# Writing out the loop over pairs of heads in a fused attention, mixture and linear-attention kernel

### What does this kernel compute?

```python
q, k, v = x @ Wq, x @ Wk, x @ Wv               # per head, x is [4, 512, 256]
def step((mem, z), (qq, kk, vv)):              # 8 segments, one after the other
    scores   = where(causal, qq @ kk.T / sqrt(DK), -inf)
    att_dot  = softmax(scores) @ vv
    att_mem  = (elu(qq) + 1) @ mem / ((elu(qq) + 1) @ z)
    sigma_k  = elu(kk) + 1
    delta    = vv - sigma_k @ mem / (sigma_k @ z)
    mem, z   = mem + sigma_k.T @ delta, z + sigma_k.sum(tokens)
    att      = beta * att_mem + (1 - beta) * att_dot
    return att @ Wo
x = x + layernorm(attention(layernorm(x)))
x = x + layernorm(moe(layernorm(x)))           # 8 experts, top 1, and a shared expert
x = x + layernorm(linear_attention(layernorm(x)))
x = x + layernorm(layernorm(x) @ (weight * scale).T + bias)
```

### What does the change do?

The loop is replaced by a Python loop over all bodies, on every engine and on the queue of weight loads. The instructions that do work and their order on each engine stay; jumps, register arithmetic and register operands go, and each wait compares with a constant.

```diff
@@ -56,36 +56,28 @@
                 bank[name] = BANKS[at]
                 turn[n, name] = used[BANKS[at]]
                 used[BANKS[at]] += 1
-    return bank, turn, [BANKS.count(k) for k in range(4)]
+    return bank, turn
 
 
 class Body:
 
-    BANK, TURN, USES = plan_banks()
-
-    def __init__(self, first, loop=None):
-        self.first, self.loop = first, loop
+    BANK, TURN = plan_banks()
+
+    def __init__(self, first):
+        self.first = first
         self.par = first % 2
-        self.chain = loop is not None or 0 <= first < H
-        self.heads_on = loop is not None or first + 1 < H
-        self.tail = loop is not None or first >= 1
+        self.chain = 0 <= first < H
+        self.heads_on = first + 1 < H
+        self.tail = first >= 1
 
     def makes(self, name):
         return in_body(self.first, name)
 
     def count(self, per_body, c=0):
-
-        v = per_body * self.first + c
-        return v if self.loop is None else v + 2 * per_body * self.loop
+        return per_body * self.first + c
 
     def turn(self, name, back=0):
-
-        v = self.TURN[self.first - back, name]
-        if self.loop is None:
-            return v
-        uses = self.USES[self.BANK[name]]
-        assert v + uses == self.TURN[self.first - back + 1, name]
-        return v + 2 * uses * self.loop
+        return self.TURN[self.first - back, name]
 
 
 def sandwich(nc, dram, out):
@@ -363,22 +355,17 @@
             x = x.rearrange("p (j x) -> p j x", j=NJ)
             return x if qk else x.rearrange("p j (a c) -> p j a c", a=2)
 
-        def bodies(eng, body):
-
-            body(Body(-1))
-            body(Body(0))
-            with eng.Fori(0, (H - 2) // 2) as turn:
-                body(Body(1, turn))
-                body(Body(2, turn))
-            body(Body(H - 1))
-            body(Body(H))
+        def bodies(body):
+
+            for n in range(-1, H + 1):
+                body(Body(n))
 
 
         @block.sync
         def _(sp):
             def load_w(g, par):
                 for c in range(3):
-                    sp.dma_start(wqkv[:, par, c], w_v[c][:, :, ds(g * DK, DK)]).then_inc(w_loaded[par], 16)
+                    sp.dma_start(wqkv[:, par, c], w_v[c][:, :, g * DK:(g + 1) * DK]).then_inc(w_loaded[par], 16)
 
             for b in range(B):
                 sp.dma_start(xin[:, b], x_v[b]).then_inc(loaded_x[b], 16)
@@ -398,9 +385,8 @@
                 sp.wait_ge(proj_done, g - 1)
                 load_w(g, par)
 
-            with sp.Fori(0, (H - 2) // 2) as turn:
-                load_next(turn * 2 + 2, 0)
-                load_next(turn * 2 + 3, 1)
+            for h in range(2, H):
+                load_next(h, h % 2)
 
 
 
@@ -503,7 +489,7 @@
                 plus_one(n, "k", 3)
                 plus_one(n, "q", 3)
 
-            bodies(pool, body)
+            bodies(body)
 
             groups = [0]
...
-                h = n.first + 1 if n.loop is None else n.first + 1 + 2 * n.loop
+                h = n.first + 1
...
-                dve.tensor_tensor(vb[:, 1 - n.par, g, :, 0:DK], w, bB[:, ds(h * P, P)].unsqueeze(1).to_broadcast([P, NJ, P]),
+                dve.tensor_tensor(vb[:, 1 - n.par, g, :, 0:DK], w, bB[:, h * P:(h + 1) * P].unsqueeze(1).to_broadcast([P, NJ, P]),
...
-                g = n.first - 1 if n.loop is None else n.first - 1 + 2 * n.loop
-                ins = act.copy(Y[:, ds(g, 1), :].rearrange("p a d -> p (a d)"), work[n.BANK[name]][:, 0:D])
+                g = n.first - 1
+                ins = act.copy(Y[:, g], work[n.BANK[name]][:, 0:D])
...
-                if not (isinstance(v, int) and v == 0):
+                if v:
                     pe.wait_ge(freed[k], v)
...
-                return 48 * k if n.loop is None else 48 * k + 48 * n.loop
+                return 48 * k
...
-            bodies(pe, body)
+            bodies(body)
```

More of the change, by code:

```diff
@@ L734, in body @@
                 sigmas(n, "q", 3)
-            bodies(dve, body)
+            bodies(body)
             dve.wait_ge(freed[Body.BANK["Wo", 0]], Body(H - 1).turn(("Wo", 0)) + 1)
@@ L1185, in body @@
                 from_memory(n, 7)
-            bodies(act, body)
+            bodies(body)
             act.copy(rowmax[:, 0], rowmax[:, 1]).then_inc(attn_done, 1)
```

### What does the profiler show before the change?

One profiled execution on the slowest core, in us unless ns is written; L12 is line 12 of the kernel. 1 busy time (PEld: TensorE's weight loads), 2 busy tenths in 40 slices (PEclk: granted clock), 3 DMA queues, 4 the chain that ended last, 5 costly groups with the idle time before them and its releaser, 6 DMA issues.

```text
span 1293.7 us, 22628 instructions
## 1 busy us (share of the span) xinstructions
PE 1193.0 (92%) x7444; PEld 888.3 (69%) x7445; DVE 759.0 (59%) x2122; ACT 609.8 (47%) x1479; POOL 224.7 (17%) x247
## 2 busy tenths in 40 slices
PE   5999999999999999999999999986999999987884
PEld 3677787777877887678777688775655555654543
DVE  5675764767666676576665666849511111285687
ACT  3565754756556566475565655742222222322010
POOL 4211110111111111111111111103130000521111
PEclk9999999999999999999999999987799999988998
DMA  8000000000000000000000000115811110211012
GB/s 280 13 6 8 14 2 14 13 1 14 1 13 14 1 14 1 14 13 1 15 5 9 15 1 1 29 37 199 301 66 45 45 41 32 73 42 58 0 33 65
DMA packets 44219, 50.13 MB, mean 39 GB/s; under 512 B 3448, under 2 KB 39936, under 8 KB 44000
## 3 DMA queue, kind: packets, MB, share of 16 engines
q1 hardware_dynamic: 41488, 41.57, 9.8%
q0 software_dynamic: 2640, 7.21, 1.7%
HBM read 36.45 MB, written 12.32 MB: 38 GB/s over the span
## 4 chain that ended last, share of the span: by engine, by line
PE 81%; DVE 7%; issue 5%; POOL 3%; ACT 2%; DMA 2%; SPq 0%; POOLq 0%; ACTq 0%; DVEq 0%
PE work L1358 18%; PE work L1440 9%; PE work L1605 9%; PE work L1373 9%; PE readp L1455 7%; PE memp L1477 6%; PE work L1418 5%; PE memp L1626 4%; PE work L1396 3%; PE work L1385 2%; PE work L1406 2%; PE work L1428 2%; PE memp L1751 1%; POOL Y L556 1%; DVE arena L753 1%
## 5 line engine op out<-in xcount | busy, mean ns | idle before, releaser
L1358 PE MATMUL work<-arena,wqkv 128*128 128x512 f32 x512 | 252.0, 617 | 15.2 <-issue 14.0
L493 POOL TENSOR_TENSOR arena<-arena,ones_s 128x512 f32<-128x512 f32 x128 | 132.5, 1042 | 681.0 <-ACT arena L1065 562.5
L1097 ACT COPY mem<-memp 128x258 f32<-128x258 f32 x224 | 73.0, 378 | 181.9 <-PE memp L1477 134.9
L1086 ACT ACTIVATE arena<-readp,rden 64x128 f32<-64x128 f32 x448 | 138.3, 357 | 41.2 <-DVE rden L634 36.6
L1605 PE MATMUL work<-arena 128*128 (+1 forms) x312 | 147.0, 615 | 7.1 <-ACT arena L1217 6.3
L1358 PEld LDWEIGHTS work<-arena,wqkv 128*128 128x128 f32 x512 | 88.8, 193 | 89.6 <-issue 80.2
L640 DVE SCALAR_TENSOR_TENSOR delta<-readp,rden,arena 64x128 f32<-64x128 f32 x384 | 134.5, 350 | 9.6
L1455 PEld LDWEIGHTS readp<-mem,arena 128*128 128x128 f32 x896 | 114.8, 193 | 31.3 <-issue 28.7
L634 DVE RECIPROCAL rden<-readp 128x2 f32<-128x2 f32 x224 | 38.0, 170 | 154.7 <-PE readp L1455 149.9
L823 DVE TENSOR_TENSOR arena<-arena,work 128x512 f32<-128x512 f32 x39 | 26.8, 687 | 168.9 <-ACT arena L1226 168.9
L1373 PE MATMUL work<-wqkv,arena 128*128 128x128 f32 x1024 | 124.9, 275 | 0.0
(11 more groups left out here) (165 smaller groups left out, 1664.2 us busy)
## 6 DMA issues: line engine op xcount, KB each, us to landing
arena<-in_L_ffn_w_gate_up_dram SPq DMA_DIRECT2D x8, 1024.0 KB, 14.2
arena<-in_L_ffn_w_down_dram SPq DMA_DIRECT2D x8, 512.0 KB, 12.4
arena<-rows_by_expert SPq DMA_DIRECT2D x23, 128.0 KB, 2.0
outputs_by_expert<-arena POOLq DMA_DIRECT2D x23, 128.0 KB, 2.0
arena<-in_L_attn_x_dram SPq DMA_DIRECT2D x4, 512.0 KB, 6.0
wqkv<-in_L_attn_Wq_dram SPq DMA_DIRECT2D x16, 128.0 KB, 2.5
wqkv<-in_L_attn_Wk_dram SPq DMA_DIRECT2D x16, 128.0 KB, 2.7
wqkv<-in_L_attn_Wv_dram SPq DMA_DIRECT2D x16, 128.0 KB, 2.9
```

Of the source, the lines that this page charges most:

```text
L493: pool.tensor_tensor(plus1[:, qk], raw[:, qk, g], ones_s[:].to_broadcast([P, S]), ALU.add).then_inc(plus1_done[c], 1)
L1086: ins = act.activation(fromm[o, g % 2, jj + p], readp[r][o, p, 0:DK], ACT.Copy, scale=rden[o, i % 2, b:b + 1])
L1358: ins = pe.matmul(w[:], wqkv[:, m, qk, x], xT[:, x, g], start=(x == 0), stop=(x == DC - 1))
```

### What were the times without the change?

| what | value |
|---|---|
| median of 3 executions | 1294.73 us (1294.21 to 1296.16) |
| the profiled execution, its own time | 1295.68 us |
| its span in the profile | 1293.7 us |
| PE busy (share of the span) | 1193.0 us (92%) |
| DVE busy | 759.0 us (59%) |
| ACT busy | 609.8 us (47%) |
| POOL busy | 224.7 us (17%) |
| PE in the chain that ended last | 81%; "issue" 5% |
| instruction queue q8 | 74 packets, 1.21 MB, 0.4% of 16 DMA engines |

### What did the forecast say?

The prediction took TensorE to bound the attention. From 1294.7 us it took off 22.1 us for six backward jumps, with nothing for constant waits or the part behind the attention, giving 1272.6 us, range 1269 to 1279 us.

### Faster or slower?

Change in run time: -1.7%.

The written-out kernel takes 1274.43 us, median of four executions (1270.39 to 1275.16), against 1295.42 us before (1294.21 to 1296.16), where one more execution of the kernel before has joined the three above. The ratio is 0.9830, with a 95% interval of 0.9813 to 0.9847: 21.0 us, or 1.6%, faster. The forecast was 1272.6 us.

The account below looks back on a forecast made before the run.

Parts of the forecast that it names:

- TensorE bounds the attention: Attention, 107.2 to 158.5 us: TensorE busy all 51.30 us, so shortening its own stream there shortens the kernel.
- a jump costs more than its idle time: TensorE's six backward jumps in the attention loop: 22.1 us, 3.7 us each, against 14.0 us of idle time.
- constants in the waits bring nothing: Waits in the attention bodies: constants bring nothing more, since TensorE has no gaps inside a straight body.
- straight code has no stalls of its own: Written-out attention bodies: only instructions to fetch are added; bodies ahead of the loop already ran at the looped pace.
- The rival that was forecast: All fourteen bodies: TensorE outruns fetch, eight more stalls at 3.7 us, about 1324 us; slower by over 0.2% had chance 0.04.
- the part behind the attention only starts earlier: Behind the attention: this part only starts earlier, with no gain or loss of its own.

Follow-up runs that it names:

- loops of 51 and 77 KB: Two of six two-turn loops of extra TensorE matmuls (200 and 300 a turn) added to the written-out kernel; 2345.62 us, against 2340.86 us with the matmuls unlooped.

### Why was the prediction right?

The main cause of the gain is TensorE's own six backward jumps, one at each repeat of the seven-turn loop: behind each of them TensorE had to fetch instructions again and stood idle meanwhile, 14.0 us in all, and 22.1 us with what followed. With TensorE alone written out the kernel took 1272.74 us against 1293.82 us, and with every engine but TensorE written out 1294.01 us.

- That TensorE bounds the attention, so that time taken from it shortens the kernel, held. It was busy for 51.30 us of 51.30 us in a stretch without a jump, and after the change for 200.00 us of 200.00 us between 400 and 600 us.
- That a jump costs more than its idle time, 3.7 us each and 22.1 us in all, held for the profiled execution it was read from. The twelve bodies across the six jumps went from 637.34 to 615.27 us, 22.07 us less. With only two jumps left (four bodies in a turn) they took 622.58 us, 3.65 us for each jump. It is no fixed price: in the profiled execution of the kernel with every engine but TensorE written out the six jumps cost 17.7 us, with 11.4 us of idle time and the clock at 1.00 behind all of them.
- The parts of the 22.1 us, as distances between starts in the two traces, summed over the six jumps: from the last product of a turn to the first projection of the next 15.0 us more than without a jump (0.90 us there), of which 14.0 us are the idle time; from that projection to the memory update 3.5 us more (1.81 us there), 3.1 us of it in the first and the third turn, whose first four matmul records took 3.26 and 3.57 us at a granted clock of 0.60 and 0.62, a mean between its two levels of 1.2 and 2.4 GHz; and from the update to the next projection 3.7 us more (0.64 us there), most of it a second pause inside the update. The prediction had only the total, and named neither the second pause nor the clock.
- That constants in the waits bring nothing held: bodies with register waits inside a turn take 51.27 us like those without.
- That straight code has no stalls of its own held: every written-out body takes 51.27 us. The rival that was forecast, a slower kernel because straight code outruns instruction fetch, had it the wrong way round, as the loop moved 74 packets of instructions for TensorE, and the straight program 58.
- That the part behind the attention only starts earlier was the weakest term. In the profiled executions 1.5 us were given back, about as much as the last output projection took longer, 9.10 us at a granted clock of 0.81 instead of 7.48 us at 1.00. Two other kernels with TensorE written out ran this projection at 1.00, and the kernel with all but TensorE written out took 9.10 us for it with TensorE's loop kept, so this comes and goes with the execution and is no effect of the change.
- That the forecast of 1272.6 us came within 1.8 us of the measured 1274.4 us is in part luck. The written-out kernels ran between 1269.3 and 1275.2 us from one execution to the next, and thirteen executions of the kernel before between 1289.1 and 1298.7 us. The forecast also started from 1294.7 us, 0.7 us under the median it was compared with in the end.

What makes a jump cost was not in the prediction, and the runs showed two conditions that both have to hold. First, the turn must be too long to be still held: with 73 KB in TensorE's turn instead of 104 KB (work left out) the same jumps cost nothing, and from 178 to 716 us, over the last six turns, no instruction packet was moved. The Trainium skill, page "Runtime: NRT & Kernel Launch", section "Instruction fetch mechanics", says that fetch is sequential and that a taken branch to code outside the held window has to wait for a DMA; it gives TensorE 128 KiB in 16 KiB blocks. The trace agrees on the wait and on blocks of 16 KB. A turn of 104 KB, less than that size, was fetched again all the same; what the fetch takes beyond the turn may be why, see below. The window of two pages that the same section names for branches does not fit TensorE here, as loops of 51 and 77 KB, more than two blocks, were not fetched again; the bound for a turn lay between 77 and 104 KB. Second, TensorE must have too little work queued when it jumps. With 6.87 us of wait-free matmuls right ahead of the jump the instructions were fetched again, 75 packets, and the body across the jump was 58.14 us, exactly 51.27 + 6.87 us. The refetch is also seen in time: at each of the six jumps of the kernel before an instruction packet starts 0.2 to 0.7 us ahead of the idle time, and the first matmul follows 1.7 to 1.9 us after that packet has ended; with the extra matmuls the packets come while these still run. So the cost is the time of the refetch. What fills the 1.7 to 1.9 us between the packet's end and the first matmul stays open.

### What carries over to other kernels?

Look for idle time of the bounding engine that nothing releases and that comes once in each turn of a loop, and take the price from the distance between two equal operations with and without a jump between them: here 3.7 us, of which the idle time showed only 2.3 us. If there is any, unroll that engine alone; here writing out the others brought nothing. Where code must stay in a loop, keep the engine's turn short enough to be held (73 KB was held here, 104 KB was not), jump rarely, or place the jump where wait-free work is queued ahead of it.

### What did the runs show of the hardware?

- A backward jump of TensorE over a turn of 104 KB cost 2.6 to 4.3 us (twelve jumps in two traces), one over four bodies, about twice as much program, 2.9 and 4.4 us (two jumps), and one over a few instructions nothing. The longer way back cost no more.
- TensorE's instructions came in packets of 16 KB at 64 bytes for each matmul or weight-load record: 10,208 more records brought 40 more packets.
- A loop that is not held fetches more than its length in every turn: 9 packets for a turn of 6.3, and 15 for a turn of 12.7. The surplus, 2 to 3 packets, does not grow with the turn, which fits a fetch that runs on past the jump. Added to the turn, it makes an estimate of some 115 and 120 KB for the turns of 73 and 77 KB that were held, and of some 145 KB for the turn of 104 KB that was not. That this sum is what decides was not tested.
- After idle times of 2.2 to 2.5 us the granted clock was at 0.60 and 0.62 in two turns of six over the next 4.3 us, and at 1.00 in the other four; behind six idle times of 1.8 to 2.2 us in another kernel, with every engine but TensorE written out, it stayed at 1.00. Where TensorE never paused it stayed at 1.00 from 200 to 800 us.
- The loops of VectorE, ScalarE and GpSimd cost the kernel nothing here: with their loops kept and TensorE's written out every body was 51.27 us. They have 16 us and more of slack in a body, so what a jump costs them was not seen.
